# The tail of an attention step, done for two tiles at a time, in a kernel of gated cross attention and a product-key FFN

## The chip, the cores and the metric

The kernel runs on the 8 cores of one Trainium2 chip. Every core runs the same program on rotated inputs, and no core talks to another. The metric is the device time of the slowest core in microseconds (us). Engines: PE is TensorE, DVE is VectorE, ACT is ScalarE, POOL is GpSimd, SP is SyncE, which issues the DMAs.

## The reference

Cut to what matters (128 batches of 64 tokens, 128 channels, 16 heads of 8 channels):

```python
q, k, v = layernorm(x) @ Wq.T, ctx @ Wk.T, ctx @ Wv.T            # heads of 8
s = q @ k.T / sqrt(8) - slope[h] * (query_pos - key_pos)
s = where(mask == 0, -inf, s)
e = exp(s - max(s))
attn = e / (1 + sum(e))
x = x + tanh(g_xattn) * (attn @ v) @ Wo.T
z = layernorm(x)                                                  # then batch norm over all 8192 rows
x = x + tanh(g_ffn) * product_key_ffn(z)                          # top 8 of 32 x 32 keys, 8 heads
```

The batch norm needs the statistics of all rows, so every core computes the attention of all 64 tiles (a tile is two batches, 128 rows) and the FFN of its own 8 tiles.

## The kernel before, in words

The engines are programmed one by one, with semaphores written out by hand, and each follows its own program in order. After a prologue (weights, the first two groups) comes a loop over steps k = 0 to 67; tile k enters at step k, and the work on one tile is spread over several steps. Four tiles are a group: g = k // 4, s = k % 4. X stays in SBUF.

Each engine has a function `step(k)`:

- PE: `scores(k)` (a mask matmul pair L934, then 16 small ones L940), `values(k-2)` (probabilities times V with a column of ones, L962), `attn_wo(k-4)` (output projection, L974, float32), `probs_T(k-1)` (transposes of the probabilities, L950), `attn_turn(k-3)` (transpose of the attended tile, L969), and one piece of the projections for a later group: `project_q` at s=0 (L892), `project_k` at s=1 (L900), `project_v` at s=2 (L909), `z_turn` (L920) and `x_turn` (L887) at s=3. Scores of step k overwrite the banks that the subtraction of step k-1 reads.
- DVE: the row maximum over heads and keys (L1288), two subtractions (`shifted_scores`, L1265), `residual(k-4)` (L1281), `attended(k-2)` (1 added to the denominator L1271, reciprocal L1273, product L1276), row statistics of the new x (`x2_stats(k-4)`, L1162) and of a later x tile (`x_stats`, L1156, up to step 47), at s=3 the batch statistics of transposed z (`z_statistics`, L1222).
- ACT: evacuation of the projections (`q_high` and `k_high` L708 and L710, `v_out` L730, `c_high` L703 and L704, `x_out` L697), copies of the transposed probabilities (L782), the exponential (L787), `attn_out` (copy of the transposed attended tile, L743).
- POOL, once per group: `ln_variance` (seven small operations that join even and odd statistics, L491 to L499) and `ln_root` (a power, L508, and a Newton step up to L517), `normalise_z` and `normalise_x` (L525), the low halves `q_low` (L538), `k_low` (L542), `c_low` (L546), and `mask_term` (int32 mask to -1e30 or 0, L552).
- SP, once per group: context load, K and Q operands of the next group from DRAM (L384, L398), writes of Q and K of the group after it to DRAM (`q_to_dram` L369, `k_to_dram` L374), every second group a mask piece (L360) and an x piece (L355) of eight tiles. `scores` of a new group waits for its operands (`qk_in`) and its mask.

Q and K pass through DRAM as two 16-bit halves, high and low. The last four tiles have their own row statistics (`last_row_stats`, L1177), since the FFN starts on them.

Of the kernel before, what the change touches and what calls it, by code (L numbers as in the profile page):

```python
# [57 lines left out]
CTX_W_SCALE = 2.0 ** 6  # L58
K_SCALE = QK_SCALE / (CTX_SCALE * CTX_W_SCALE)
# [51 lines left out]
def gated_block(nc, x, ctx_T, kpos, mask_T, g_x, g_f, wq_T, wk_T, wv_T, wo_T, gamma, beta, w_ffn, keys_T,  # L111
# [10 lines left out]
    with es:  # L122
# [10 lines left out]
        idb = sb("idb", [P, P], BF16)  # L133
# [20 lines left out]
        ln_in = sb("ln_in", [P, 2, 2 * G4, 6])  # L154
# [5 lines left out]
        ln_b = sb("ln_b", [P, 2 * G4])  # L160
# [53 lines left out]
        den = carve([P, H])  # L214
        aT = carve([P, P])
# [13 lines left out]
        WvP = zcarve([P, 2, D], F16)  # L229

# [48 lines left out]
        attn_T, attn_T_sb, wo_ok, x2_ok = (sem(n) for n in ("attn_T", "attn_T_sb", "wo_ok", "x2_ok"))  # L279
# [36 lines left out]
        def wo_place(i):  # L316

            return PS[:, 7, 2 * P:3 * P] if i < T - 4 else PS[:, 4 + i % 2, 0:P]
# [10 lines left out]
        LN_STEPS = 11  # L329
# [23 lines left out]
        def _(sp):  # L353
# [84 lines left out]
            load_x(2)  # L438
            for g in range(NG):
# [28 lines left out]
        def _(pool):  # L468
            pool.memset(idf, 0.0).then_inc(ids, 1)
            pool.memset(idb, 0.0).then_inc(ids, 1)  # L470
            pool.memset(idh, 0.0).then_inc(ids, 1)
            pool.wait_ge(ids, 3)
            for m in (idf, idb, idh):
                pool.affine_select(out=m, in_=m, compare_op=ALU.not_equal, fill=1.0, base=0,
                                   pattern=[[-1, P]], channel_multiplier=1).then_inc(ids, 1)

            pool.memset(minus_half, -0.5).then_inc(ids, 1)
            for par in range(2):
                pool.memset(Qp[par].rearrange("p g c s t -> p (g c s t)").bitcast(F32), 0.0).then_inc(zeros, 1)
# [3 lines left out]
            def ln_variance(n):  # L483

                nonlocal ln_count
                par, sl = n % 2, ln_slots(n)
                wait(pool, stat1_ok, x_stats_by(n))
                wait(pool, stat2_ok, G4 * (n - 2))
                me, m2e, mo, m2o = (ln_in[:, par, sl, k] for k in (1, 2, 4, 5))
                mean, var, a, b = ln_mean[:, par, sl], ln_var[:, par, sl], ln_a[:, sl], ln_b[:, sl]  # L490
                pool.tensor_tensor(mean, me, mo, ALU.add).then_inc(ln_step, 1)  # L491
                pool.tensor_tensor(a, me, mo, ALU.subtract).then_inc(ln_step, 1)
                pool.tensor_tensor(b, m2e, m2o, ALU.add).then_inc(ln_step, 1)
                pool.wait_ge(ln_step, ln_count + 3)
                pool.tensor_scalar(mean, mean, -0.5, None, ALU.mult).then_inc(ln_step, 1)
                pool.tensor_tensor(a, a, a, ALU.mult).then_inc(ln_step, 1)
                pool.tensor_scalar(b, b, 4.0 / D, 4.0 * EPS, ALU.mult, ALU.add).then_inc(ln_step, 1)
                pool.wait_ge(ln_step, ln_count + 6)
                pool.tensor_tensor(var, a, b, ALU.add).then_inc(var_ok, 1)  # L499
                ln_count += 6  # L500
# [47 lines left out]
            def mask_term(g):  # L548
# [3 lines left out]
                pool.tensor_scalar(mb[g % 2], maskI[:, n % MASK_SLOTS, at:at + G4], 0.0, MASKED, ALU.is_equal,  # L552
                                   ALU.mult).then_inc(mask_ok, 1)

            pool.wait_ge(ids, 7)
# [23 lines left out]
            for g in range(NG + 1):  # L579
                if g >= 1:  # L580
# [8 lines left out]
                if g + 3 < NG:  # L589
                    normalise_x(g + 3, range(0, 2))  # L590
                if g + 2 < NG:
                    k_low(g + 2)
                if g + 3 < NG:
                    normalise_x(g + 3, range(2, G4))
                if g + 1 < NG:
                    mask_term(g + 1)
                if g + 3 < NG:
                    c_low(g + 3)
# [94 lines left out]
        def _(act):  # L693
# [41 lines left out]
            def z_out(g):  # L735
                if g < OG:
                    wait(act, z_stat, g + 1)
                    act.activation(ZT[:, GT * g:GT * g + GT], PS[:, 1, :], ACT.Copy).then_inc(z_sb, 1)

            def attn_out(i):  # L740
                wait(act, attn_T, i + 1)
                wait(act, wo_ok, i)
                act.activation(aT, PS[:, 0, 0:P], ACT.Copy).then_inc(attn_T_sb, 1)  # L743
# [15 lines left out]
            def step(k):  # L759
                g, s = divmod(k - 1, G4)  # L760
# [3 lines left out]
                elif k <= T + G4:  # L764
                    if s == 0 and g + 2 < NG:
                        q_high(g + 2)
                    if s == 1 and g + 2 < NG:
                        k_high(g + 2)
                    if s == 2 and g + 2 < NG:
                        v_out(g + 2)  # L770
                    if s == 2 and g + 3 < NG:
                        c_high(g + 3)
                    if s == 3 and g + 3 < NG:
                        x_out(g + 3)
                    if s == 3 and g >= 2:
                        z_out(g - 2)
# [12 lines left out]
                if 3 <= k < T + 3:  # L789
                    attn_out(k - 3)  # L790
# [87 lines left out]
        def _(pe):  # L878
            pe.wait_ge(ids, 6)
# [33 lines left out]
            def z_turn(g, bank=1):  # L913
# [11 lines left out]
            def scores(i):  # L925
# [5 lines left out]
                for n in range(NR):  # L931
# [3 lines left out]
                              idb[r, r].unsqueeze(1).broadcast_to([64, HG, S]), start=True, stop=False, skip_group_check=True)  # L935
# [18 lines left out]
            def values(i):  # L954
# [3 lines left out]
                wait(pe, attn_ok, i)  # L958
                wait(pe, x2_ok, min(i - 2, T - 4))
                for p in range(HP):  # L960
                    for c in range(2):
                        last = pe.matmul(PS[64 * c:64 * c + 64, 7, 18 * p:18 * p + 18], ET[i % 2][:, p, 64 * c:64 * c + 64],  # L962
                                         Vt[g % VBUFS][:, t, c, p], start=True, stop=True)
                last.then_inc(av_ok, 1)

            def attn_turn(i):
                pe.wait_ge(attn_ok, i + 1)
                wait(pe, attn_T_sb, i)
                pe.transpose(PS[:, 0, 0:P], attn[:, i % 2].rearrange("p h d -> p (h d)"), idf).then_inc(attn_T, 1)  # L969

            def attn_wo(i):
                pe.wait_ge(attn_T_sb, i + 1)
                wait(pe, x2_ok, i if i <= T - 4 else i - 1)
                pe.matmul(wo_place(i), aT, WoT, start=True, stop=True).then_inc(wo_ok, 1)  # L974
# [26 lines left out]
            def step(k):  # L1001
# [8 lines left out]
                if 2 <= k < T + 2:  # L1010
                    values(k - 2)
                if k == T + 2:
                    attn_turn(k - 3)
                if 4 <= k:
                    attn_wo(k - 4)
                if 1 <= k < T + 1:
                    probs_T(k - 1)
                if 3 <= k < T + 2:
                    attn_turn(k - 3)
                if k in (T, T + 1):  # L1020
                    ffn_keys(k - T)
                if s == 0 and g + 2 < NG:
                    wait(pe, z_stat, g - 2)
                    wait(pe, z_sb, min(OG, g - 2))
                    project_q(g + 2)
                if s == 1 and g + 2 < NG:
# [4 lines left out]
                if s == 3 and g >= 2:  # L1031
                    wait(pe, v_sb, min(NG, g + 3))
                    wait(pe, z_stat, g - 2)
                    z_turn(g - 2)
# [510 lines left out]
```

## Time and profile before

| | |
|---|---|
| median of 3 runs | 438.81 us (437.04 to 439.64) |
| profiled execution | 435.73 us; span of the slowest core (core 1) 433.9 us |
| spans of the 8 cores | 428.2 to 433.9 us |
| busy: PE, DVE | 344.0 us (79%), 379.3 us (87%) |
| busy: ACT, POOL | 264.1 us (61%), 236.6 us (55%) |
| chain that ended last | PE 34%, DVE 30%, ACT 19%, issue 11% |

```profile
## 2 busy tenths in 40 slices
PE   0456999999999999999999998989885032659985
PEld 0224777878878878887887887778452032548885
DVE  4546978999999999999999989996799999999962
ACT  2145979989988988988988986664745101312110
POOL 4951647797798987787787766215114634100000
PEclk9995989999999999999999999999998565657669
DMA  6547653653654554653453433600000000000000
```

A slice is 10.8 us; a digit is the busy share of the engine in tenths. PEclk is the share of TensorE's clock that was granted. An execution's own time lies 1.8 us above the span of its slowest core. The first row maximum starts at 36.5 us and the last at 289.2 us; from about 303 us on the FFN runs. A start-to-start distance of two instructions of one engine says what the first costs there; the length of a row is longer, since ends overlap with the next start.

### The profile page before, as it was taken

What the parts mean: (1) busy time and instruction counts of PE and PEld (TensorE: products, weight loads), DVE (VectorE), ACT (ScalarE), POOL (GpSimd) and SP (SyncE); (2) the same over time, 40 slices, a digit from 0 to 9 for tenths busy, and PEclk for the clock granted to TensorE, in tenths of its full rate; (3) what the DMA queues carried; (4) which work ended last, traced back from release to release, by engine and by line L of the source; (5) the groups of instructions that cost most, each with busy time, mean ns of one, the idle gap of its engine ahead of it and who ended that gap; (6) DMA issues with size and microseconds to landing.
All of it is one profiled execution on the core that took longest, in us unless ns stands there. A gap on an engine that the chain in (4) does not pass through costs nothing.

```text
span 433.9 us, 15069 instructions; the slowest of 8 cores (428.2 to 433.9 us)
## 1 busy us (share of the span) xinstructions
PE 344.0 (79%) x5686; PEld 283.1 (65%) x5686; DVE 379.3 (87%) x1318; ACT 264.1 (61%) x565; POOL 236.6 (55%) x483
## 2 busy tenths in 40 slices
PE   0456999999999999999999998989885032659985
PEld 0224777878878878887887887778452032548885
DVE  4546978999999999999999989996799999999962
ACT  2145979989988988988988986664745101312110
POOL 4951647797798987787787766215114634100000
PEclk9995989999999999999999999999998565657669
DMA  6547653653654554653453433600000000000000
GB/s 162 143 103 191 177 141 110 183 127 107 191 121 108 156 167 98 194 138 105 157 113 108 135 102 84 224 2 2 2 1 1 1 1 2 2 3 3 15 14 26
DMA packets 54487, 40.33 MB, mean 93 GB/s; under 512 B 7440, under 2 KB 46352, under 8 KB 54416
## 3 DMA queue, kind: packets, MB, share of 16 engines
q1 hardware_dynamic: 54416, 39.38, 34.2%
q8 instruction: 46, 0.75, 0.8%
q14 instruction: 25, 0.20, 0.2%
HBM read 29.92 MB, written 9.18 MB: 90 GB/s over the span
## 4 chain that ended last, share of the span: by engine, by line
PE 34%; DVE 30%; ACT 19%; issue 11%; DMA 3%; POOL 2%; SPq 1%; ACTq 0%; DVEq 0%; POOLq 0%
PE PS L950 7%; PE PS L962 7%; ACT AR L787 6%; DVE A L1354 5%; DVE AR L1429 5%; ACT AR L730 4%; PE PS L974 4%; PE PS L892 4%; ACT AR L782 4%; DVE AR L1265 3%; DVE AR L1288 3%; DVE AR L1416 3%; PE PS L934 2%; PE PS L1122 2%; PE PS L900 2%
## 5 line engine op out<-in xcount | busy, mean ns | idle before, releaser
L782 ACT ACTIVATE AR<-PS 128x512 f32<-128x512 f32 x128 | 69.8, 596 | 39.5 <-PE PS L950 38.9
L1288 DVE TENSOR_REDUCE AR<-PS 128x16 f32<-128x1024 f32 x64 | 77.6, 1212 | 10.2 <-PE PS L940 10.1
L1265 DVE TENSOR_TENSOR AR<-PS,AR 128x512 f32<-128x512 f32 x128 | 82.4, 686 | 2.2
L962 PE MATMUL PS<-AR 128*64 128x18 f32 x2048 | 71.5, 212 | 12.6 <-ACT AR L782 6.5
L962 PEld LDWEIGHTS PS<-AR 128*64 128x64 f32 x2048 | 66.0, 138 | 17.7 <-ACT AR L782 11.1
L787 ACT ACTIVATE AR<-AR 128x512 f32<-128x512 f32 x128 | 73.7, 632 | 0.0
L950 PE MATMUL PS<-idf,AR 128*128 128x128 f32 x512 | 68.2, 277 | 0.0
L950 PEld LDWEIGHTS PS<-idf,AR 128*128 128x128 f32 x512 | 59.2, 143 | 0.1
L525 POOL TENSOR_SCALAR AR<-X,ln_mean,ln_rstd 128x128 f32<-128x128 f32 x112 | 48.9, 449 | 1.6
L1354 DVE TENSOR_TENSOR A<-AR,iota 128x4096 f16<-128x4096 f16 x16 | 36.9, 2308 | 0.0
L869 ACT ACTIVATE AR<-PS 128x512 f16<-128x512 f32 x16 | 9.4, 596 | 41.4 <-PE PS L1103 41.4
L974 PE MATMUL PS<-AR 128*128 128x128 f32 x128 | 31.2, 325 | 1.6 <-ACT AR L743 0.4
L940 PEld LDWEIGHTS PS<-AR 64*128 64x128 f16 x1024 | 27.9, 114 | 6.8 <-issue 0.5
L552 POOL TENSOR_SCALAR AR<-AR 128x512 bf16<-128x512 int32 x16 | 31.2, 1953 | 1.4
L1071 PE MATMUL PS<-idh,planes 128*128 128x128 f16 x80 | 8.4, 302 | 28.3 <-POOL planes L657 17.5
L934 PE MATMUL PS<-idb,AR 64*128 64x512 bf16 x128 | 26.2, 393 | 4.0 <-DMA AR<-q_d 3.8
L940 PE MATMUL PS<-AR 64*128 64x64 f16 x1024 | 28.3, 195 | 0.0
L1103 PEld LDWEIGHTS PS<-AR,A 64*128 64x128 f16 x1024 | 18.6, 114 | 14.3 <-DVE A L1354 12.3
L1103 PE MATMUL PS<-AR,A 64*128 64x16 f16 x1024 | 19.9, 176 | 9.8 <-DVE AR L1468 8.5
L508 POOL TENSOR_TENSOR ln_pow<-ln_var,minus_half 128x8 f32<-128x8 f32 (+1 forms) x18 | 26.8, 1492 | 1.4
L1071 PEld LDWEIGHTS PS<-idh,planes 128*128 128x128 f16 x80 | 8.0, 143 | 29.3 <-POOL planes L657 18.3
L900 PE MATMUL PS<-A 128*128 128x512 f16 x48 | 14.6, 418 | 15.1 <-DVE A L1237 12.1
(145 smaller groups left out, 750.5 us busy)
## 6 DMA issues: line engine op xcount, KB each, us to landing
AR<-k_d SPq DMA_DIRECT2D x96, 64.0 KB, 3.0
AR<-q_d SPq DMA_DIRECT2D x96, 64.0 KB, 3.5
X<-in_x SPq DMA_DIRECT2D x8, 512.0 KB, 6.9
AR<-in_ctx_T SPq DMA_DIRECT2D x16, 256.0 KB, 5.5
AR<-in_mask_T SPq DMA_DIRECT2D x8, 512.0 KB, 4.8
k_d<-AR SPq DMA_DIRECT2D x16, 256.0 KB, 2.3
q_d<-AR SPq DMA_DIRECT2D x16, 256.0 KB, 2.5
AR<-kpos_d SPq DMA_DIRECT2D x16, 128.0 KB, 3.9
```

The lines of the kernel that those rows point to most:

```text
L525: pool.tensor_scalar(dst[:, t, :], X[:, G4 * g + t, :], ln_mean[:, n % 2, i:i + 1], ln_rstd[:, n % 2, i:i + 1], ALU.add, ALU.mult).then_in ...
L782: act.activation(e_sb[:, 512 * n:512 * n + 512], PS[:, 5 + n, :], ACT.Copy).then_inc(e_T_sb, 1)
L787: act.activation(e[:, 512 * n:512 * n + 512], e[:, 512 * n:512 * n + 512], ACT.Exp, scale=1.0 / SCORE).then_inc(probs, 1)
L934: pe.matmul(PS[:, 3 + n, :].rearrange("p (h k) -> p h k", k=S), mb[par][r, t], idb[r, r].unsqueeze(1).broadcast_to([64, HG, S]), start=Tru ...
L940: last = pe.matmul(PS[:, 3 + n, S * h:S * h + S], Qp[par][r, h].rearrange("p c s t -> p (c s) t")[:, :, t], Kp[par][r, h, t], start=False, ...
L950: last = pe.transpose(PS[:, 5 + n, c * P:c * P + P], E[i % 2][:, 2 * p:2 * p + 2, :].rearrange("p h k -> p (h k)"), idf)
L962: last = pe.matmul(PS[64 * c:64 * c + 64, 7, 18 * p:18 * p + 18], ET[i % 2][:, p, 64 * c:64 * c + 64], Vt[g % VBUFS][:, t, c, p], start=Tr ...
L974: pe.matmul(wo_place(i), aT, WoT, start=True, stop=True).then_inc(wo_ok, 1)
L1103: last = pe.matmul(PS[:, 2 * (n % RING) + a, 2 * LO * t:2 * LO * t + 2 * LO], A[r, n % A_SLOTS, u, :, k], Bm[p % 2].rearrange("p u c l k - ...
L1265: dve.tensor_tensor(E[i % 2][:, hs, :], PS[:, 3 + n, :].rearrange("p (h k) -> p h k", k=S), rows(smax[:, hs], S), ALU.subtract).then_inc(s ...
L1288: dve.tensor_reduce(smax, PS[:, 3:5, :].rearrange("p b (h k) -> p (b h) k", k=S), AX.X, ALU.max).then_inc(max_ok, 1)
L1354: dve.tensor_tensor(A[:, n % A_SLOTS], of_unit(hi16[:, p], gi).unsqueeze(2).broadcast_to(shape), iota.unsqueeze(1).broadcast_to(shape), AL ...
```

## The change

- The tail of a step is done for a pair of tiles. The attended values of both tiles lie in one PSUM bank (banks 7 and 0 by turns), with the output projection beside them. One reciprocal (32 columns) and one product serve both tiles; the 1 of the denominator comes from PE, which seeds the denominator columns with a matmul of the identity and ones.
- The output projection is done in 16-bit halves: ACT copies the transposed pair as its high half (256 columns, scaled by 16), DVE subtracts it from PSUM for the low half (`attn_low`, new), PE forms three products per tile (high x high, high x low, low x high) with WoP, the two halves of Wo, made on DVE in the prologue. One `residual` serves both tiles.
- Row statistics: one `bn_stats` reads two tiles by turns, so that its even elements are one tile and its odd ones the other. `ln_variance` then has two operations in place of seven.
- The order within a step: on PE, `attn_turn` and `attn_wo` at even and odd steps; at s=0 `z_turn` (of group g-3) first and `values` behind `probs_T`; `x_turn` beside `project_v` at s=2, `project_q` of group g+3 at s=3. On ACT `v_out` and `x_out` at s=3, `c_high` at the end of s=1. On DVE `attn_low` between maximum and subtraction of odd steps, `residual` and `attended` in odd steps, `x2_stats` in even ones, `z_statistics` at s=0, `x_stats` at s=2 and ahead of the maximum of s=3.
- POOL converts the mask first (the constant -1e30 moves to the matrix that PE multiplies with), then roots, `normalise_x`, `c_low`, `q_low`, `normalise_z`, `k_low`. SP loads mask pieces one piece (two groups) earlier.

The core of the diff:

```diff
+            load_mask(1)
             for g in range(NG):
...
-                if g % 2 == 0 and g // 2 + 1 < T // XPIECE:
-                    load_mask(g // 2 + 1)
+                if g % 2 == 0:
+                    if g // 2 + 2 < T // XPIECE:
+                        load_mask(g // 2 + 2)
...
+                pool.tensor_scalar(ln_var[:, par, sl], ln_in[:, par, sl, 2], 4.0 / D, 4.0 * EPS, ALU.mult,
+                                   ALU.add).then_inc(var_ok, 1)
+                pool.tensor_scalar(ln_mean[:, par, sl], ln_in[:, par, sl, 1], -1.0, None, ALU.mult).then_inc(ln_step, 1)
...
             for g in range(NG + 1):
+                if g + 1 < NG:
+                    mask_term(g + 1)
...
+                if g + 3 < NG:
+                    normalise_x(g + 3, range(G4))
+                    c_low(g + 3)
+                if g + 2 < NG:
+                    q_low(g + 2)
                 if g >= 2:
                     normalise_z(g - 2)
                 if g + 2 < NG:
-                    q_low(g + 2)
...
                     k_low(g + 2)
...
+            def attn_out(pr):
+                wait(act, attn_T, pr + 1)
+                wait(act, wo_ok, pr)
+                act.activation(aP[:, 0], PS[:, tail_bank(pr), 0:2 * P], ACT.Copy, scale=ATTN_SCALE).then_inc(attn_hi, 1)
...
+                if i % 2 == 0:
+                    wait(pe, x2_ok, i // 2 - 1)
+                    pe.matmul(PS[:, tail_bank(i // 2), 0:2 * (HD + 1) * H].rearrange("p (n e) -> p n e", e=HD + 1)[:, :, HD],
+                              idh, ones, start=True, stop=False, skip_group_check=True)
...
+            def attn_wo(pr):
+                if pr == 0:
+                    pe.wait_ge(wkv_ok, 3)
+                pe.wait_ge(attn_lo, pr + 1)
+                for j in range(2):
+                    for of_a, of_w in PRODUCTS:
+                        last = pe.matmul(wo_place(pr)[:, P * j:P * j + P], aP[:, of_a, P * j:P * j + P], WoP[:, of_w],
+                                         start=(of_a, of_w) == PRODUCTS[0], stop=(of_a, of_w) == PRODUCTS[-1])
+                last.then_inc(wo_ok, 1)
...
+            def two_stats(n, slot, i):
+
+                j = slot + i % G4
+                return dve.bn_stats(ln_in[:, n % 2, j:j + 2, :].rearrange("p t k -> p (t k)"),
+                                    X[:, i:i + 2, :].rearrange("p t d -> p d t"))
...
+            def attended(pr):
+                dve.wait_ge(av_ok, 2 * pr + 2)
+                o = PS[:, tail_bank(pr), 0:2 * (HD + 1) * H].rearrange("p (t h e) -> p t h e", t=2, e=HD + 1)
+                dve.reciprocal(den, o[:, :, :, HD]).then_inc(den_ok, 1)
+                dve.wait_ge(den_ok, pr + 1)
+                wait(dve, attn_T, pr)
+                dve.tensor_tensor(attn, o[:, :, :, 0:HD], rows(den, HD), ALU.mult).then_inc(attn_ok, 1)
+
+            def attn_low(pr):
+                dve.wait_ge(attn_hi, pr + 1)
+                dve.scalar_tensor_tensor(aP[:, 1], PS[:, tail_bank(pr), 0:2 * P], ATTN_SCALE, aP[:, 0], ALU.mult,
+                                         ALU.subtract).then_inc(attn_lo, 1)
```

## Rows read from the trace of the kernel before

**Rows 1.** Busy time by stretch: us, then PE, PEld, DVE, ACT, POOL, clock, DMA.

```profile
36.53:69.59 33.06, 30.85 (x451) 23.74 (x451) 27.68 (x60) 26.70 (x56) 16.81 (x28) 0.84 0.64 164
134.77:150.88 16.11, 15.45 (x271) 12.96 (x271) 15.53 (x38) 14.21 (x32) 14.80 (x26) 1.00 0.45 123
231.45:247.35 15.90, 15.34 (x269) 12.89 (x269) 14.86 (x34) 14.00 (x32) 12.44 (x25) 1.00 0.43 126
263.46:278.45 14.99, 13.13 (x247) 11.34 (x243) 14.57 (x34) 8.99 (x20) 6.82 (x18) 1.00 0.62 180
```

**Rows 2.** Waits: engine line, what it waited for, us in total, times, longest.

```profile
PE PS L962 <- ACT AR L782: 6.5, 13, 0.9
```

**Rows 3.** DVE in order of time, one step: start, us, instruction.

```profile
138.90 1.23 DVE L1288 TENSOR_REDUCE AR<-PS 128x16 f32<-128x1024 f32 x1
140.16 1.29 DVE L1265 TENSOR_TENSOR AR<-PS,AR 128x512 f32<-128x512 f32 x2
141.36 0.34 DVE L1281 SCALAR_TENSOR_TENSOR X<-PS,gates,X 128x128 f32<-128x128 f32 x1
141.62 0.16 DVE L1271 TENSOR_SCALAR AR<-PS 128x16 f32<-128x16 f32 x1
...
142.31 0.28 DVE L1162 BATCH_NORM_STATS2 ln_in<-X 128x6 f32<-128x128 f32 x1
...
142.70 1.21 DVE L1288 TENSOR_REDUCE AR<-PS 128x16 f32<-128x1024 f32 x1
```

**Rows 4.** PE in order of time, from the projection of V on.

```profile
145.00 0.83 PE L909 MATMUL PS<-A 128*128 128x128 f16 x12
145.77 0.39 PE L934 MATMUL PS<-idb,AR 64*128 64x512 bf16 x2
...
146.44 1.11 PE L962 MATMUL PS<-AR 128*64 128x18 f32 x32
147.48 0.49 PE L974 MATMUL PS<-AR 128*128 128x128 f32 x2
147.81 1.04 PE L950 MATMUL PS<-idf,AR 128*128 128x128 f32 x8
...
148.79 0.60 PE L920 MATMUL PS<-idf,AR 128*128 128x128 f32 x4
149.22 0.60 PE L887 MATMUL PS<-idf,AR 128*128 128x128 f32 x4
149.76 0.39 PE L934 MATMUL PS<-idb,AR 64*128 64x512 bf16 x2
```

**Rows 5.** Groups of DVE by form: count, busy us, mean ns, idle before.

```profile
L1273 DVE RECIPROCAL AR<-AR 128x16 f32<-128x16 f32 x64 | 16.2, 253 | 2.2
...
L1468 DVE TENSOR_TENSOR AR<-AR,PS 128x512 f32<-128x512 f32 x16 | 10.8, 679 | 5.9 <-PE PS L1113 5.8
...
L1222 DVE BATCH_NORM_STATS2 z_stats<-PS 128x6 f32<-128x512 f32 x15 | 10.2, 681 | 0.0
...
L1461 DVE RECIPROCAL AR<-AR 128x32 f32<-128x32 f32 x1 | 0.4, 352 | 0.0
```

**Rows 6.** POOL, then SP, of the group from 150.88, and the landing of loads.

```profile
152.59 1.66 POOL L508 TENSOR_TENSOR ln_pow<-ln_var,minus_half 128x8 f32<-128x8 f32 x1
...
160.31 1.17 POOL L542 TENSOR_TENSOR AR<-AR 128x512 f16<-128x512 f32 x1 [1.09 <-ACT AR L710]
161.45 0.89 POOL L525 TENSOR_SCALAR AR<-X,ln_mean,ln_rstd 128x128 f32<-128x128 f32 x2
...
161.56 0.33 SPq L374 DMA_DIRECT2D k_d<-AR  x1
...
168.74 4.14 SPq L398 DMA_DIRECT2D AR<-q_d  x6
...
AR<-q_d SPq DMA_DIRECT2D x96, 64.0 KB, 3.5
```

**Rows 7.** DVE ahead of the first normalisation, and what ended its wait.

```profile
16.82 2.37 DVE L1170 TENSOR_SCALAR AR<-X,ln_mean,ln_rstd 128x128 f32<-128x128 f32 x4 [1.86 <-POOL ln_rstd L517]
```

More of the change, by code:

```diff
@@ L58 @@
 CTX_W_SCALE = 2.0 ** 6
+ATTN_SCALE = 2.0 ** 4
 K_SCALE = QK_SCALE / (CTX_SCALE * CTX_W_SCALE)
@@ L229, in gated_block @@
         WvP = zcarve([P, 2, D], F16)
+        WoP = zcarve([P, 2, D], F16)
         carve, at = carver(AR, WORDS)
@@ L488, in ln_variance @@
                 wait(pool, stat2_ok, G4 * (n - 2))
[L489 to L500, printed above, removed]
+                pool.tensor_scalar(ln_var[:, par, sl], ln_in[:, par, sl, 2], 4.0 / D, 4.0 * EPS, ALU.mult,
+                                   ALU.add).then_inc(var_ok, 1)
+                pool.tensor_scalar(ln_mean[:, par, sl], ln_in[:, par, sl, 1], -1.0, None, ALU.mult).then_inc(ln_step, 1)
+                ln_count += 1
             def ln_root(n):
@@ L737, in z_out @@
                     wait(act, z_stat, g + 1)
[L738 to L743, printed above, removed]
+                    act.activation(ZT[:, GT * g:GT * g + GT], PS[:, 2, :], ACT.Copy).then_inc(z_sb, 1)
+            def attn_out(pr):
+                wait(act, attn_T, pr + 1)
+                wait(act, wo_ok, pr)
+                act.activation(aP[:, 0], PS[:, tail_bank(pr), 0:2 * P], ACT.Copy, scale=ATTN_SCALE).then_inc(attn_hi, 1)
             c_high(0)
@@ L763, in step @@
                     c_high(2)
[L764 to L776, printed above, removed]
+                if k == 1:
+                    q_high(2)
+                if s == 0 and 3 <= g + 2 < NG:
+                    q_high(g + 2)
+                if s == 1 and g >= 3:
+                    z_out(g - 3)
+                if s == 2 and g + 2 < NG:
+                    k_high(g + 2)
+                if s == 3 and g + 3 < NG:
+                    x_out(g + 3)
+                if s == 3 and g + 2 < NG:
+                    v_out(g + 2)
                 if 1 <= k <= T:
@@ L788, in step @@
                                        scale=1.0 / SCORE).then_inc(probs, 1)
-                if 3 <= k < T + 3:
-                    attn_out(k - 3)
+                if s in (0, 2) and 4 <= k < T + 3:
+                    attn_out(k // 2 - 2)
+                if s == 1 and g + 3 < NG:
+                    c_high(g + 3)
             for k in range(T + 4):
@@ L1030, in step @@
                     project_v(g + 2)
[L1031 to L1034, printed above, removed]
-                if s == 3 and g + 3 < NG:
+                if s == 2 and g + 3 < NG:
                     pe.wait_ge(k_hi, g + 3)
                     x_turn(g + 3)
+                if s == 3 and g + 3 < NG:
+                    pe.wait_ge(v_sb, g + 3)
+                    project_q(g + 3)
+                if k == T + 3:
+                    z_turn(NG - 2, 1)
             for k in range(T + 4):
@@ L1228, in _ @@
             dve.tensor_tensor(pos_parts[:, 1], posF, pos_parts[:, 0], ALU.subtract).then_inc(pos_ok, 1)
-            for i in range(XPIECE):
+            for i in range(0, XPIECE, 2):
                 x_stats(i)
@@ L1251, in _ @@
             c_low(1)
-            for i in range(XPIECE, 2 * XPIECE):
+            for i in range(XPIECE, 2 * XPIECE, 2):
                 x_stats(i)
@@ L1289, in step @@
                                       ALU.max).then_inc(max_ok, 1)
+                if s in (1, 3) and 5 <= k:
+                    attn_low(k // 2 - 2)
                 if k < T:
```

170 lines of the change are left out of this document (78 added, 92 removed).

## The prediction

> **What bounds the kernel now.** I read the 40 slices first: DVE, PE and ACT are near full from about 36 to 290 us, the 64 steps of the attention loop, and DVE alone stays full in the FFN after it. The change touches what runs before about 303 us, so I cut the loop into windows from one row maximum (L1288) to another. A steady group of four steps takes 16.11 us, and in it PE is busy 15.45 and DVE 15.53 at a granted clock of 1.00 [rows 1]. Both engines are at 96%, so shortening one alone would be worth little. The window of steps 48 to 51 shows it: the statistics of later x tiles have run out, DVE has 0.67 us less to do, and the group is only 0.2 us shorter [rows 1]. PE's lost time stands in the view of waits: the product with V (L962) waits for ACT's copies of the transposed probabilities (L782) [rows 2]. In the last groups no projections are left, PE has room (13.1 of 15.0), and DVE sets the 15 us [rows 1].
>
> DVE's timeline shows a step without a gap [rows 3]: maximum 1.26 us start to start, two subtractions 1.20, residual 0.26, the three operations of the attended tile 0.69, two row statistics 0.39; together 3.80. PE's timeline gives, start to start [rows 4]: projection of V 0.77, scores 0.67, V product 1.04, output projection 0.33, nine transposes 0.98 (0.109 each), z transposes 0.43, x transposes 0.54.
>
> **DVE, part by part.** Statistics of 512 elements last 681 ns, of 128 elements 0.28 us: 1.04 ns an element, so widening an operation from 128 to 256 adds 0.13 us [rows 3, 5]. One pair of tiles then costs: residual 0.26 + 0.13 = 0.39; statistics twice 0.195 + 0.13, 0.66 in all; attended 0.69, less 0.19 for the addition that goes, plus 0.10 for a reciprocal of 32 instead of 16 (352 against 253 ns [rows 5]), plus 0.13 for the product: 0.73. New is attn_low, the low half of the attended values, of the residual's form: 0.39. Its bounds are 0.26 (the row at half its width) and 0.60 (512 elements); I take 0.39. Sum 2.17 per pair against 2 x 1.34 = 2.68: 0.5 less per pair, 1.0 per group. DVE's own sum falls from 4 x 3.80 + 0.60 (z statistics) = 15.8 to 14.8 us.
>
> The statistics now read two tiles by turns, 512 bytes apart. No row of DVE shows an SBUF read of that kind. The nearest is a product whose PSUM operand is read in steps of 64 bytes: 512 elements in 679 ns, as long as the statistics of 512 elements side by side [rows 5]. I take no surcharge; the other end is a doubled rate, 0.27 us on each of four instructions a group.
>
> The Trainium skill, page "SBUF — State Buffer", section "Door 1: The DMA port swizzle", speaks against this edit: SBUF has 16-byte lines, and an access that moves to another line pays. By that rule the sum would lose the 1.07 us per group named as the other end; the row above shows no such cost, but for PSUM only.
>
> **PE.** Four output projections of 0.33 become twelve 16-bit products; the twelve of the projection of V take 0.77 [rows 4], so -0.55 per group. The two seeding matmuls per group that put the 1 into the denominators are bounded by 0 and 0.39 each (the mask pair L934, sixteen times as wide [rows 4]); I take 0.1, nearer to nothing. PE's sum goes from 15.45 to about 15.1.
>
> **What then sets a group.** Neither sum is reached, since scores need the subtraction before them and the maximum needs the scores. I follow the new order from the maximum of step s=0. To that of s=1 DVE has 1.26 + 1.20 + 0.60 + 0.33 = 3.39. From there to PE's scores of s=2: 1.26, attn_low 0.39, the subtractions to their end 1.29 [rows 3], and a hand-over under 0.1: 3.0. PE's step s=2 is the longest, because the x transposes move into it beside the projection of V: 0.67 + 1.04 + 0.1 + 0.87 + 0.22 + 0.77 + 0.54 = 4.21. Scores and hand-over are 0.70, and DVE's odd step 1.26 + 0.39 + 1.20 + 0.39 + 0.73 = 3.97. Together 3.39 + 3.0 + 4.21 + 0.70 + 3.97 = 15.27; I take 15.3, 0.8 below 16.11. The V product's wait for ACT should mostly go: in s=0, after ACT's long V evacuation, it now comes behind the transposes.
>
> **Edits at nothing.** The mask loads go out two groups earlier in the same places of SP's queue, except one of 512 KB ahead of the second group's operands. The mask conversion moves to POOL's head, into the time in which POOL would wait for the statistics. WoP's two instructions and the second gate scaling stand on DVE just before step 0, where it waits for the first scores; without that cover they cost 0.6, at 0.2 each (half of the pair of statistics [rows 3]).
>
> **Sums outside the steady groups.** Ahead of the loop DVE stands 1.86 us for the first reciprocal roots [rows 7]. They come five POOL operations and one wait earlier, and everything to step 0 hangs on them: -1.9 (bounds 0 and -3). The first two groups, 33.06 us [rows 1], run in part at the lower level of the clock (mean 0.84); DVE has few pairs there: -0.5, bounds -3 and +1.5. The edges of the windows [rows 1] give the rest. Four groups from 69.59 to 134.77, 65.2 us, become 61.2: -4.0. One group -0.8. Five from 150.88 to 231.45, 80.6, become 76.5: -4.1. Two to 263.46, 32.0, become 30.6: -1.4. Without projections a group is 3.39 + 3.97 + 3.31 + 3.97 = 14.6 (3.31: maximum, subtractions and scores without filling) against 14.99, and the last steps gain 0.1: -0.45. Behind the last scores both tiles of the last pair wait for each other and go through the extra attn_low (0.39): +0.4, bounds 0 and 1. Sum: -1.9 - 0.5 - 4.0 - 0.8 - 4.1 - 1.4 - 0.45 + 0.4 = -12.75 us. The profiled execution took 435.73 us (span 433.9); 423.0 is a ratio of 0.971. The median of the runs shown is 438.81, 3 us above it; times the ratio, **426.0 us**, with 420 to 431 as this case's own range.
>
> **Rivals.**
> - *PE keeps its stalls.* In the steady group it is not busy for 0.66 us, and attn_out, x_out and the V evacuation still share ACT, which is busy 14.2 of 16.1 [rows 1]. Then the group is 15.1 + 0.66 = 15.76, a gain of 0.35 instead of 0.8; over 13 groups -4.6, with the terms outside -7: 431.5. Against it: the V product moves behind the transposes where it waited.
> - *Interleaved reading costs double.* DVE's sum is then 14.8 + 1.07 = 15.9, which leaves 0.2 of 16.11, and the prologue's statistics eat 1 us (eight at 0.27, half of them on the way to step 0): 13 x 0.2, and 0.9 from the prologue, and 1 from the ends make -4.5, 434. Against it stands the PSUM row [rows 5]. The Trainium skill's rule quoted above speaks for it.
> - *The operands come too late (slower).* POOL writes the low half of K last in a group. Today the row maximum of s=0 stands at 150.88 [rows 1]; that instruction ends at 161.48, its write leaves SP at 161.56, and the last Q operand load is issued by 172.88 and lands 3.5 us later, at 176.4 [rows 6]. The scores that need it stand two groups on, 0.7 before 183.1, so 6 us are spare. The change lets the roots wait for statistics at the end of step s=0 (3.4 us later) and shortens what stands ahead of the power from 1.7 us (150.88 to 152.59) to some 0.5. Ahead of k_low it puts c_low (1.2, like k_low) and two more normalisations (0.9), and the 1.09 of waiting there goes [rows 6]. The write leaves 3.4 - 1.2 + 2.1 - 1.1 = 3.2 us later, at +13.9 instead of +10.7 in its group; with 14.8 to the landing that is +28.7. Two groups of 15.3 leave 29.9 for it: 1.2 spare. Each us beyond costs 0.5 per group. Slower than before it becomes from 32.2 - 0.7 - 28.7 = 2.8 us of further delay on (3.6 with the other gains); 5 us would give 1.1 over the old group, 13 times, less 2: near 451. For it: the spare time shrinks from 6 to about 1, and a second chain through ACT's c_high hangs on it. Against it: the measured issue times repeat closely.
> - *Only bookkeeping moves.* The gain of the loop is eaten by jitter between DVE's odd and even steps, 3.97 and 3.3: then just the prologue's 1.9 us stay, 437.
>
> **Chances.** Forecast 0.66, PE's stalls 0.12, interleaving 0.10, late operands 0.08, bookkeeping 0.04. About 0.5% (2.2 us) is what a measurement of this kernel can tell from no change. Above 441 lies the late-operand case and a share of the tails (0.10); between 436.6 and 441 the bookkeeping case and the slow end of interleaving (0.06); the rest, 0.84, is faster. The range 419 to 435.5 takes in the forecast with its bounds (first groups at -3, prologue at -3), PE's stalls, and most of interleaving; what it leaves out is about 0.2.
>
> **What would show it.** The row statistics should last near 0.41 us for 256 elements; 0.7 would mean the interleaving rival. The distance of the maxima should be 3.4, 4.0, 3.9 and 4.0 us over s=0 to 3, 15.3 in sum; with PE's step s=2 as the one that DVE waits for. Idle time of DVE after s=2 and of no other step supports the chain; a wait of PE's mask or score matmuls for a DMA of Q supports late operands; a V product that still waits for ACT, the stalls. The first maximum should stand near 34.6 instead of 36.5 us. I am wrong if the groups stay above 15.9, or fall below 14.9, for then DVE's own sum, not the chain, sets them.

## The result, and the profile after

The changed kernel takes 436.25 us (median of 20 runs, 431.93 to 443.33) against 438.39 for the kernel before on the same chips (20 runs): a ratio of 0.9916, 95% interval 0.9889 to 0.9943. The forecast was 426.0 us with a range of 419 to 435.5, a ratio of 0.971. So the time lies outside the range, and about 0.9% came where 2.9% was forecast. All ratios here leave out slow executions, those over 1.5% above their kernel's fastest among them (6 of 20 here), so they can lie below the quotient of the medians, which is 0.995 here.

The spans of the cores say at once that it is not a matter of every group. In the profiled execution (443.33 us, the longest of the 20) they run from 420.0 to 441.5 us; before, all eight lay between 428.2 and 433.9. The mean of its eight cores, 426.7 us, is close to that of all 20 executions (427.6), so its waits are of the usual amount, but many fell on one core. From the core view of the changed kernel:

```profile
core 2: 441.5 us, clock 0.884
core 3: 434.1 us, clock 0.906
...
core 7: 420.0 us, clock 0.894
```

Some cores reach what was forecast, and the time is that of the slowest. A group on core 7, from one row maximum (now L1310) of s=0 to the next, in the columns of [rows 1]:

```profile
125.13:140.34 15.21, 15.21 (x276) 12.68 (x277) 14.46 (x25) 13.82 (x30) 12.89 (x21) 1.00 0.37 108
```

15.21 us where 15.27 was forecast and 16.11 stood before [rows 1]. The same group on DVE, in order of time (start, us, instruction, idle time ahead of it); it answers to [rows 3]:

```profile
125.13 1.22 DVE L1310 TENSOR_REDUCE AR<-PS 128x16 f32<-128x1024 f32 x1 [0.85 <-PE PS L938]
...
128.20 0.42 DVE L1164 BATCH_NORM_STATS2 ln_in<-X 128x6 f32<-128x256 f32 x1
128.53 1.21 DVE L1310 TENSOR_REDUCE AR<-PS 128x16 f32<-128x1024 f32 x1
129.66 0.42 DVE L1294 SCALAR_TENSOR_TENSOR AR<-PS,AR 128x256 f16<-128x256 f32 x1
129.99 1.28 DVE L1281 TENSOR_TENSOR AR<-PS,AR 128x512 f32<-128x512 f32 x2
131.18 0.48 DVE L1300 SCALAR_TENSOR_TENSOR X<-PS,gates,X 128x256 f32<-128x256 f32 x1
131.57 0.35 DVE L1287 RECIPROCAL AR<-PS 128x32 f32<-128x32 f32 x1
...
132.30 1.22 DVE L1310 TENSOR_REDUCE AR<-PS 128x16 f32<-128x1024 f32 x1
...
136.23 1.23 DVE L1310 TENSOR_REDUCE AR<-PS 128x16 f32<-128x1024 f32 x1 [0.38 <-PE PS L938]
...
140.34 1.23 DVE L1310 TENSOR_REDUCE AR<-PS 128x16 f32<-128x1024 f32 x1 [0.24 <-PE PS L938]
```

Row statistics of two tiles last 0.42 us, and the steps 3.40, 3.77, 3.93 and 4.11. What takes the gain away shows on core 2, where single groups last 16 to 20 us; on each other core other groups are long. Three groups of its page (busy us, mean ns, idle time ahead and what ended it):

```profile
L1310 DVE TENSOR_REDUCE AR<-PS 128x16 f32<-128x1024 f32 x64 | 78.0, 1218 | 34.7 <-PE PS L938 34.7
...
L963 PE MATMUL PS<-AR 128*64 128x18 f32 x2048 | 72.1, 213 | 3.2 <-issue 3.2
...
L932 PE MATMUL PS<-masked,AR 64*128 64x512 bf16 x128 | 28.3, 394 | 10.6 <-DMA AR<-q_d 9.7
```

The V product no longer waits for ACT [rows 2]. Two waits for loads are new in the loop: ACT stands for the context, and the mask product that opens the scores stands for the Q operands. From the waits of core 2 (us in total, times, longest; of the 9.7 the longest, 7.2, stands ahead of the first row maximum, where 3.8 stood before the change too):

```profile
ACT A L700 <- DMA AR<-in_ctx_T: 11.5, 6, 3.0
PE PS L932 <- DMA AR<-q_d: 9.7, 4, 7.2
```

The chain of waits of core 2 tells how two such groups come about (start, us, what):

```profile
150.50 1.13 POOL AR L543
...
153.03 9.00 DMA AR<-in_ctx_T
...
162.59 0.62 ACT AR L701
...
163.29 1.16 POOL A L547
164.44 1.09 POOL AR L539
165.54 1.74 POOL AR L526 x4
167.28 1.14 POOL AR L543
...
168.49 2.08 DMA k_d<-AR
...
179.60 6.10 DMA AR<-q_d
...
185.74 0.39 PE PS L932 x2
```

POOL ends k_low (L543) at 151.63. Only behind the K write, and every second group behind a mask and an x load of 512 KB, does SP issue the next context load; here it lands after 9 us. ACT's c_high (L700, L701) has been standing for it, POOL's c_low (L547) for c_high, and behind c_low stand q_low (L539), four z (L526) and the next k_low. Its write leaves and takes 2.08 us from 168.49, the twelve operand loads follow one behind the other, the last lands at 185.70, and the scores start there. The late context makes this group 17.3 us long, and the late operands the next one 16.2. Two loads are bound to one instruction, the K write.

From the traces I worked out the spare time of both loads for groups 3 to 15 of all eight cores (104 groups): from a context's landing to c_high, and from the last operand's landing to the scores (0.7 us ahead of the row maximum, as in the prediction). Times in a group count from its first row maximum; the context is that of three groups on. The operands' landings stand in the trace for 98 of the 104 groups before and 91 after; the expectations below, written before, speak of 104 and of 1.4 us of spare.

| | before | after |
|---|---|---|
| K write leaves, in its group | +10.7 | +13.95 |
| from there to the last operand's landing: median, 90th percentile, longest | 14.7, 17.1, 18.4 | 15.1, 17.6, 20.8 |
| spare of the operands, median; groups that wait (under 0.5 us) | 5.8; 0 of 98 | 1.2; 29 of 91 |
| context load leaves, c_high starts | -4.1, +13.8 | -0.9, +7.0 |
| spare of the context, median, least; groups that wait (under 0.6 us) | 13.6, 8.0; 0 of 104 | 3.7, 0; 30 of 104 |

Which of the two costs more, the lengths of the groups say. Of the 88 groups 2 to 12 of the eight cores, 27 last over 15.6 us. In 13 of them only the context was late, in 9 only the operands of the next group, in 3 both; the last two ran at a granted clock of 0.90 and 0.94, right behind groups of 17.9 and 18.2 us. Over 15.21 us these sets lost 21.4, 12.5, 2.7 and 2.6 us, 4.9 us per core in all. The context is the larger half.

### The profile page after: what moved, and what is told of

Same layout as the page of the kernel before. It is cut to its first block, busy times and chain, and to the rows that moved or that the text cites. A ratio compares the mean times of both kernels' runs of the same rounds, so it can differ in the third digit from the quotient of the medians.

```text
span 441.5 us, 14740 instructions; the slowest of 8 cores (420.0 to 441.5 us)
## 1 busy us (share of the span) xinstructions
PE 349.6 (79%) x5782; PEld 287.1 (65%) x5782; DVE 363.3 (82%) x1131; ACT 259.5 (59%) x533; POOL 211.4 (48%) x394
## 3 DMA queue, kind: packets, MB, share of 16 engines
q1 hardware_dynamic: 54416, 39.38, 34.7%
## 4 chain that ended last, share of the span: by engine, by line
DVE 28%; PE 21%; DMA 18%; POOL 11%; issue 9%; SPq 8%; ACT 4%; DVEq 0%; POOLq 0%; ACTq 0%
DMA AR<-in_ctx_T 13%; DVE A L1379 5%; DVE AR L1454 5%; PE PS L963 4%; PE PS L948 3%; POOL AR L526 3%; SPq L390 3%; SPq L404 3%; DVE AR L1310 3%; DVE AR L1441 3%; PE PS L1132 2%; DVE AR L1281 2%; DMA AR<-q_d 2%; DVE AR L1405 2%; DVE AR L1493 2%
## 5 line engine op out<-in xcount | busy, mean ns | idle before, releaser
L1310 DVE TENSOR_REDUCE AR<-PS 128x16 f32<-128x1024 f32 x64 | 78.0, 1218 | 34.7 <-PE PS L938 34.7
L948 PE MATMUL PS<-idf,AR 128*128 128x128 f32 x512 | 71.6, 285 | 0.0
L948 PEld LDWEIGHTS PS<-idf,AR 128*128 128x128 f32 x512 | 57.6, 144 | 1.5
L526 POOL TENSOR_SCALAR AR<-X,ln_mean,ln_rstd 128x128 f32<-128x128 f32 x112 | 48.9, 451 | 1.6
L498 POOL TENSOR_SCALAR ln_var<-ln_in 128x8 f32<-128x8 f32 (+1 forms) x18 | 3.7, 207 | 76.8 <-DVE ln_in L1164 76.7
L932 PE MATMUL PS<-masked,AR 64*128 64x512 bf16 x128 | 28.3, 394 | 10.6 <-DMA AR<-q_d 9.7
L938 PE MATMUL PS<-AR 64*128 64x64 f16 x1024 | 29.5, 196 | 0.8 <-issue 0.8
L547 POOL TENSOR_TENSOR A<-AR,A 128x512 f16<-128x512 f32 x13 | 15.2, 1166 | 30.3 <-ACT AR L701 30.3
L932 PEld LDWEIGHTS PS<-masked,AR 64*128 64x128 bf16 x128 | 7.0, 93 | 34.5 <-issue 19.0
```

The costliest lines, as they stand in the source:

```text
L526: pool.tensor_scalar(dst[:, t, :], X[:, G4 * g + t, :], ln_mean[:, n % 2, i:i + 1], ln_rstd[:, n % 2, i:i + 1], ALU.add, ALU.mult).then_in ...
L932: pe.matmul(PS[:, 3 + n, :].rearrange("p (h k) -> p h k", k=S), mb[par][r, t], masked[r, r].unsqueeze(1).broadcast_to([64, HG, S]), start= ...
L938: last = pe.matmul(PS[:, 3 + n, S * h:S * h + S], Qp[par][r, h].rearrange("p c s t -> p (c s) t")[:, :, t], Kp[par][r, h, t], start=False, ...
L948: last = pe.transpose(PS[:, 5 + n, c * P:c * P + P], E[i % 2][:, 2 * p:2 * p + 2, :].rearrange("p h k -> p (h k)"), idf)
L1310: dve.tensor_reduce(smax, PS[:, 3:5, :].rearrange("p b (h k) -> p (b h) k", k=S), AX.X, ALU.max).then_inc(max_ok, 1)
```

## The experiments

Theory 1: the context chain makes the long groups. Theory 2: the operand chain does. Theory 3: POOL's new order is simply too long. Theories A and B are on the tail. All ratios are to the kernel before, with 95% intervals.

**Context load earlier.**

```diff
-                if g + 3 < NG:
-                    load_ctx(g + 3)
                 if g + 1 < NG:
                     k_operands(g + 1)
                     q_operands(g + 1)
+                if g + 4 < NG:
+                    load_ctx(g + 4)
```

> The changed kernel, but SyncE issues the load of the context that stands three groups ahead behind the Q/K operands of the group before instead of at the top of its loop: some 6 us earlier (the 12 operand issues end near +8.5 us of a group, and the load now leaves at -0.9 us of the next). Theory 1 (context cycle): the wait of ScalarE's c_high at +7.0 us of a group is what makes single groups 16 to 20 us long; with the load 6 us earlier its spare is 3 us or more everywhere, every group on every core takes 15.2 us, the stretch from the first to the last row maximum takes 240 us on all cores (changed kernel: mean 243.5, up to 254), and the time is 426 to 428 us, ratio to the kernel before 0.972 to 0.977. Theory 2 (Q/K operands land too late, as the prediction's slow rival had it): long groups stay where they are, ratio 0.985 to 0.995. Theory 3 (the reordered GpSimd sequence is too long for a group): no change, 0.992.

Measured: 1.0015 (0.9977 to 1.0054), slower than the changed kernel. The context's waits fell from 30 to 5 groups, but the operands' rose from 29 to 47, for they now landed 15.6 us after the K write (90th percentile 18.2). Theory 1 alone falls: the context on time gains nothing while the operands come later. That the context's 256 KB now hold up the operand loads ahead of it fits, but no run separates it from chance.

**c_low behind k_low again.**

```diff
-                    c_low(g + 3)
                 if g + 2 < NG:
                     q_low(g + 2)
 ...
                     k_low(g + 2)
+                if g + 3 < NG:
+                    c_low(g + 3)
```

> The changed kernel, but GpSimd's low part of the context (c_low) stands behind k_low again, as before the change, and not ahead of q_low. It cuts the way from a late context over GpSimd to the K write, and leaves ScalarE's own wait for the context at +7.0 us. Theory 1: ScalarE still stands at c_high when the context lands late, so most long groups stay; what goes is only what the late context did to the K write: ratio 0.982 to 0.990. Theory 3 (the GpSimd order alone closes the cycle): long groups go, 0.972 to 0.977. Theory 2: no change, 0.992.

Measured: 0.9811 (0.9757 to 0.9865). The K write left at +12.8, 13 groups waited for operands and 25 for the context. Theory 1's number came, but not by its reason alone: with one instruction less ahead of k_low, groups 2 to 12 lost 3.5 us by late operands alone (12.5 in the changed kernel) and 9.9 by late contexts alone (21.4). The earlier write eases both.

**Mask and x load behind the context load.**

```diff
                 if g + 3 < NG:
                     load_ctx(g + 3)
+                if g % 2 == 1:
+                    ...load_mask(g // 2 + 2), load_x(g // 2 + 3)
```

> The changed kernel, but the two 512 KB loads (a mask piece and an x piece, every second group) are issued behind the context load instead of ahead of it. Theory 1 with the two loads as its trigger: contexts that land 6 to 11 us after their issue are those behind the two loads (2.6 to 4 us in the other groups); they now land within 4 us and leave 1.3 us earlier, c_high waits nowhere, groups 15.2 us, ratio 0.972 to 0.98, unless the two loads now delay the Q/K operands issued right behind them (landing 4.1 us so far, spare 0 to 3.5 us): then groups of odd number are 1 to 3 us long instead, ratio 0.985 to 0.995, which theory 2 expects too.

Measured: 0.9899 (0.9867 to 0.993). Waits for the context 6, for the operands 40 (of 97 on record): the two big loads are the trigger of late contexts, and behind the context they go along with late operands. The time is that of the changed kernel, as the second case of the expectation had it.

**Products in the tail's wait.**

```diff
+                if k == T + 3:
+                    ffn_keys(2)
                 if s in (1, 3) and 5 <= k:
                     attn_wo((k - 5) // 2)
```

> The changed kernel, but 8 of the last 16 ffn_keys products are issued ahead of the last pair's output projection, so TensorE works while it waits for the low part of the last pair's attention. Theory A (the tail's extra 4 us is in good part a matter of TensorE's order and clock: after its wait it runs ffn_keys, the first expert product and the last turn of z one behind the other at the lower clock): the last turn of z starts when its input is there, near +15.3 us of the last row maximum instead of +17.5, the first MAX8 at +21.4 instead of +23.9, the time falls by 2 to 2.5 us, ratio 0.986. Theory B (the last pair's serial chain alone sets it): no change, 0.992.

Measured: 0.9795 (0.9706 to 0.9884). The interval is wide, and the median of all six executions, 434.91 us, is 0.991 of the kernel before (0.995 in the changed kernel): the time settles little. The trace is clearer: from the last row maximum to the end the mean core took 146.9 us instead of 148.5. First PE's tail in the changed kernel (core 1, last row maximum at 271.74), then here (core 5, at 279.62):

```profile
282.65 0.79 PE L980 MATMUL PS<-A,AR 128*128 128x128 f16 x6 [1.00 <-DVE AR L1294]
283.24 1.06 PE L918 MATMUL PS<-idf,AR 128*128 128x128 f32 x4
284.09 3.46 PE L991 MATMUL PS<-A 128*128 128x32 f32 x16
287.36 2.05 PE L1064 MATMUL PS<-ZT,kinT 128*128 128x256 f32 x4
289.21 1.06 PE L918 MATMUL PS<-idf,AR 128*128 128x128 f32 x4
```

```profile
289.38 0.98 PE L991 MATMUL PS<-A 128*128 128x32 f32 x8
290.55 0.51 PE L980 MATMUL PS<-A,AR 128*128 128x128 f16 x6 [0.18 <-DVE AR L1295]
290.89 0.61 PE L918 MATMUL PS<-idf,AR 128*128 128x128 f32 x4
291.34 0.98 PE L991 MATMUL PS<-A 128*128 128x32 f32 x8
...
294.69 1.21 PE L918 MATMUL PS<-idf,AR 128*128 128x128 f32 x4 [1.44 <-ACT AR L796]
```

In the changed kernel PE stands 1.00 us for the last attn_low, and everything behind it lasts nearly twice as long; the last turn of z (L918 at 289.21) is late by PE's queue. With the wait filled, that turn waits for its input and not for PE. Four cores came out 2.6 us under the mean of the changed kernel; on the other four the clock had fallen ahead of that wait already (8 products of L991 in 1.78 us on core 1, 1.03 on core 5), and they came out 1.3 us under it or 0.3 over. But from the last shift of z to the end of its statistics all eight cores took 2.5 to 2.7 us, at either level of the clock, and 4.3 to 4.4 in the changed kernel. So Theory A holds for this part, by the order of PE's work. The granted clock stands in the windows of the changed kernel (core 1), columns as in [rows 1]:

```profile
271.74:282.65 10.91, 8.80 (x149) 8.06 (x150) 7.51 (x18) 4.52 (x10) 3.95 (x11) 1.00 0.01 2
282.65:290.27 7.62, 7.62 (x35) 7.15 (x36) 3.83 (x17) 3.63 (x6) 1.37 (x2) 0.50 0.01 2
```

1.00 up to the wait, 0.50 behind it: of the two levels, 2.4 and 1.2 GHz. That this wait made it fall is not shown: on cores 2 and 4 of the changed kernel it fell 3.3 and 4.1 us ahead of the wait's end.

**Q operands ahead of K operands.**

```diff
+                    wait(sp, scores_ok, G4 * g)
+                    q_operands(g + 1)
                     k_operands(g + 1)
-                    q_operands(g + 1)
```

> The changed kernel, but SyncE issues the six loads of the Q operands ahead of the six of the K operands and their positions; so the Q operands no longer stand behind the wait for the K write to land (2 to 4 us). Theory 2' (after the runs so far: the operand chain K write at +13.95 us, its landing, twelve issues, landing, has 1.4 us of spare and 29 of 104 groups wait for it): spare 4 us, hardly a group waits for operands. The context's waits (30 of 104) stay. The stretch from first to last row maximum falls from a mean of 243.5 us to 241 to 242, ratio to the kernel before 0.980 to 0.988. Theory 1 (only the context decides): no change, 0.992.

Measured: 1.0119 (1.003 to 1.0208), slower than either kernel. The Q operands had 3.7 us of spare in the median and none was waited for; but k_operands ends with the load of the key positions, and now that was the last to land. From the chain of core 3:

```profile
47.96 9.12 DMA AR<-kpos_d
...
57.13 0.61 PE PS L933 x2
```

Counted with the positions, 33 groups waited. What I had left out of the chain was this load. But about as many groups wait in the changed kernel; the loss stands at the start of the loop. The first two groups took 36.2 us on the mean core (31.4 in the changed kernel), the thirteen behind them no longer than there. On cores 1, 3, 5 and 6 the positions of the second group took 9.1 to 10.8 us to land and PE stood 3.6 to 5.3 us for them. On three of the four, the group behind ran at a granted clock of 0.70 to 0.73 and lasted 19.4 to 19.9 us with no load late, so it lost about as much again.

**k_low ahead of c_low and z.**

```diff
-                    c_low(g + 3)
                 if g + 2 < NG:
                     q_low(g + 2)
+                    k_low(g + 2)
+                if g + 3 < NG:
+                    c_low(g + 3)
                 if g >= 2:
                     normalise_z(g - 2)
-                if g + 2 < NG:
-                    k_low(g + 2)
```

> The changed kernel, but GpSimd does x, q_low, k_low, c_low and only then z, so k_low no longer stands behind c_low (1.17 us) and the four z (1.74 us): the K write leaves at about +11.0 us of its group instead of +13.95 (before the change: +10.7), and the context load issued behind it 2.9 us earlier too. Theory 2' and theory 1 together (two chains hang on the same K write): spare of the operands 4.3 us, of the context load 2.9 us more, nearly all groups 15.2 us on every core, first to last row maximum 240 us (at most 243), ratio 0.970 to 0.977. If ScalarE's k_high and not GpSimd's queue sets k_low, the write does not move and the ratio stays near 0.981 to 0.992.

Measured: 0.9744 (0.9679 to 0.9809). SP's queue in the changed kernel (core 7, group from 125.13), and then here (core 2, group from 128.25):

```profile
139.07 0.34 SPq L380 DMA_DIRECT2D k_d<-AR  x1
...
140.43 0.58 SPq L370 DMA_DIRECT2D AR<-in_ctx_T  x1
```

```profile
139.38 0.33 SPq L380 DMA_DIRECT2D k_d<-AR  x1
...
140.73 0.58 SPq L370 DMA_DIRECT2D AR<-in_ctx_T  x1
```

The write leaves at +11.1 instead of +13.94, and the context load with it. Operands were waited for in 4 groups (of 97), the context in 10, none of the 88 groups 2 to 12 lasted over 15.6 us, and from the first to the last row maximum the mean core took 238.4 us (slowest 240.5), against 243.5 (254.2) in the changed kernel and 251.7 (255.4) before. By the time of the K write, +13.95, +12.8, +11.1, the ratios go 0.992, 0.981, 0.974 (the intervals of the last two overlap). Theories 1 and 2 both hold, as two chains on one write; theory 3 falls as far as POOL's amount of work goes, for POOL does the same work here.

**Both edits of SP's order.** The context load as in the first run, and Q ahead of K.

> The changed kernel with both changes in SyncE's order: the context load behind the operands of the group before (alone: 1.0015) and the Q operands ahead of the K operands. GpSimd's order is the changed one. If the two chains are all there is, neither waits now: groups 15.2 us, 0.970 to 0.978, though the context load alone lost time. If the GpSimd order itself costs: 0.985 or more.

Measured: 1.0077 (1.0022 to 1.0132). The context waits in 4 groups, the operands, positions last, in 53 of 98. Its number is that of the second case, but not for the reason given: the positions were left out of both.

**Early k_low, Q ahead of K, products in the wait.**

> The changed kernel with GpSimd's order x, q_low, k_low, c_low, z, with the Q operands ahead of the K operands, and with 8 of the last 16 ffn_keys products ahead of the last output projection. Two chains and the tail's order: loop 240 us on all cores, tail 146 to 147 us (148.5 in the changed kernel), ratio 0.962 to 0.972. If the spread of the cores has another source than these two chains, the slowest core stays 8 us above the mean and the ratio is 0.98 or more.

Measured: 0.9895 (0.9828 to 0.9962). Operand waits 14 of 98, loop 244.3 us. Most of what it lost against the early K write alone (238.4) stands in the first two groups again, 35.5 us instead of 31.2: on cores 1, 3, 4 and 7 the positions took 8.7 to 11.1 us to land, and PE stood 2.1 to 7.0 us for them.

**Early k_low and products in the wait.** SP's order as in the changed kernel.

> The changed kernel with GpSimd's order x, q_low, k_low, c_low, z (alone: 0.974) and with 8 of the last 16 ffn_keys products ahead of the last output projection (alone: the stretch behind the last row maximum 146.9 us in the mean instead of 148.5). SyncE's order is that of the changed kernel. Two chains with their spare back and TensorE's order in the tail add up: loop 238 to 240 us, tail 146 to 147 us, ratio 0.966 to 0.972. If the gains don't add (a late core decides in either case), 0.974 or more.

Measured: **0.9663 (0.9626 to 0.97)**, 425.2 us: the best of all, 3.4% under the kernel before. The profiled loop took 240.2 us on the mean core, with 8 waits for operands and 14 for the context, the stretch behind it 147.0. The interval overlaps that of the early K write alone, so that the products add to it is read from that stretch (148.7 there), not from the time.

**The same, with the positions ahead of the K operands.**

```diff
                 wait(sp, scores_ok, G4 * (g - 1))
+                if 1 in batches:
+                    sp.dma_start(Kp[par][3:P:4]..., kpos_d...).then_inc(qk_in[par], 16)
                 wait(sp, k_wr, 16 * (g + 1))
```

> The kernel k_low_early_keys with one more edit: the load of the key positions (128 KB, 4.7 to 5 us to landing, up to 9) is issued ahead of the six loads of the K operands, in the wait for the K write to land, and not behind them. Where the Q operands were put ahead of K, this load became the last of its group to land, which is my reading of why that run lost (33 of 104 groups waited for it): if so, taking it off the chain's end gives the operands 0.6 us more spare and costs nothing, ratio 0.964 to 0.972, loop at most that of k_low_early_keys. If its traffic ahead of the K operands holds them up, the operands land later and the loop is longer by 1 to 3 us.

Measured: 0.972 (0.968 to 0.9759). The operands landed 13.8 us after the K write instead of 15.5, and no group of the 97 on record waited. So the positions, put last, do set the last landing; in the order with Q first this was not tried. A gain in time is not shown: the intervals of the two kernels overlap.

**No mask loads.** `load_mask` is called for pieces 0 and 1 only, so from the fifth group on the masks of the first four groups stand in for the right ones.

> The changed kernel without the loads of mask pieces 2 to 7 (512 KB each; pieces 0 and 1 are converted again in their place, so 3 MB less is read and part of the computation is changed); orders as in the changed kernel. If the spread of the landings is the DMA traffic of this kernel itself (context behind an x and a mask load: 6 to 11 us; alone: 2.6 to 4), the waits for the context fall from 30 of 104 to 10 or fewer, those for the Q/K operands from 29 to some 20, loop 240 to 242 us, ratio 0.978 to 0.985. If the spread comes from the other cores or from the operands' own small packets, nothing changes: 0.99.

Measured: 0.9798 (0.9759 to 0.9838). Context waits fell from 30 to 8, as expected; operand waits did not (39), and the loop of the profiled execution is as long as in the changed kernel (243.4 us). So mask traffic makes late contexts; why the operands come later with less traffic stays open.

## Why the prediction was wrong

*The group of 15.3 us: right where no load is late.* 15.21 against 15.27. The reason was off: DVE waits 0.24 to 0.85 us ahead of step s=0 too and not only behind s=2, and PE is busy in all 15.21 us. PE's sum, put at 15.1, sets the group, not the alternation of DVE and PE from which 15.27 was added up, so that it came so near is in part luck. DVE's parts came as worked out, start to start: residual 0.39, the attended pair 0.73, statistics 0.33; attn_low took 0.33, not 0.39.

*The interleaved reading: no surcharge.* 0.42 us for 256 elements that alternate 512 bytes apart, 0.41 worked out, 0.7 by the rival. By the Trainium skill, page "SBUF — State Buffer", section "Door 1: The DMA port swizzle", an access that crosses to a new 16-byte line pays a penalty. This trace does not agree: here each element lies in another line than the one before it, and 0.42 us is what side-by-side elements lead to expect.

*The loads: the step that failed.* The forecast gave its gain of 0.8 us to every group of the slowest core and put the waits for loads at nothing: late operands were a rival with a chance of 0.08, late contexts half a sentence of it. Waits for both cost 4.9 us on the mean core, and more on the slowest.

*The operands.* The slow rival had the place, the time of the write (+13.9; measured +13.95) and the spare (1.2; measured 1.2 in the median). It was given 0.08 on the ground that "the measured issue times repeat closely". They don't: in the trace of before, the K write left at +10.7 to +11.7 in most groups, but its landing took 2.0 to 4.8 us, and the last operand was issued 9.8 to 15.1 us after the write. The 14.8 us to the last landing were one window of one core [rows 6]; over 98 groups the same trace ran from a median of 14.7 to 17.1 at the 90th percentile and 18.4 at most. With 1.2 to spare, all beyond 16.0 us wait: 16 of those 98, and 29 of 91 did after the change. The rival's price was wrong in the other way: it put one delay on every group, 451 us, where the delays strike single groups of single cores.

*The context load: a chain named and not worked out.* c_high is 6.7 us earlier in its group and its load 3.2 later: 10 us of spare gone, and the larger half of the loss. On the mean core the loop shrank by 8.2 us instead of the 11.25 forecast; with k_low early, almost without waits for either load, it shrinks by 13.3. And every core is late in other groups, so that the slowest pays for more of them than the mean.

*The prologue: -1.9, measured -0.5* (first maximum at 34.7 instead of 35.2, mean of the cores; 33.9 to 36.6 in the eleven other kernels, so no gain that can be told from none). POOL's roots were the end of the chain on the core that I read [rows 7], but now the landings of the first context (5.6 to 7.4 us) and of the first Q write (4.1 to 7.2) stand on the chain, and POOL's roots no longer do.

*The tail: +0.4, bounds 0 and 1; measured +3.6.* From the last row maximum, core 0 before and after: end of the last residual 11.21 and 12.26 us (+1.05), from there to the last shift 1.54 and 2.53 (+1.0: both tiles' last statistics now follow one residual), from there to the end of the z statistics 2.48 and 4.36 (+1.9: PE's queue, the part that the filled wait gave back). Only the first was counted, and too small.

Forecast and result by these terms: -12.75 was forecast; on the mean core -0.5 - 8.2 + 3.6 = -5.1 came, and of that the median shows 2.1 (438.39 to 436.25), because the slowest core is now 7.0 us above the mean of the eight (mean of 20 executions) and was 4.5 above it before (mean of 51; 2.1 in the profiled one).

## What to carry to other kernels

When an edit uses up the spare time of a load, hold the spare left against the spread of the landing over all cores and groups, not against one window: with eight cores the slowest decides, and it pays for the tail of that spread. Follow every load that is issued behind the moved instruction on its queue, to each of its users, and count all transfers of a set, the last one above all. Look at the first groups by themselves: there one late load can cost more than all waits behind it. A wait that opens on PE near the end of a stage is a place for products that are due anyway.

## What the runs showed of the hardware

In the changed kernel the same 256 KB load of the context took 2.6 to 5.1 us alone (48 loads, median 2.9), 3.9 to 5.5 behind one 512 KB load of its core (8, median 4.4) and 5.5 to 11.1 behind two (48, median 7.3).

In the changed kernel's tail PE stands 1.1 us at 3.9 us behind the last row maximum and 0.9 to 1.0 us at 10.9 to 12.2. On all eight cores the granted clock fell to 0.50 between 8.2 and 11.4 us, for 6.8 to 13.7 us; on cores 2 and 4 that was ahead of the second wait. Before the change PE stood 0.65 and 0.43 us there, and on all eight cores the clock stayed at 1.00 up to 18 us or longer.
